# Scaling the attention context in place on ScalarE instead of GpSimd, and placing GpSimd's other work behind the probabilities' subtraction

**Trace summary.** The page is one execution under the profiler, slowest core; times in us unless marked ns, Lnnn a source line. Parts: engine busy times, 40 slices in busy tenths (PEclk is TensorE's granted clock), DMA queues, the critical chain, the costliest instruction groups (busy, mean ns, idle before and its releaser), DMA issues. The chain is left out here.

```text
span 3601.0 us, 84335 instructions
## 1 busy us (share of the span) xinstructions
PE 3476.2 (97%) x27796; PEld 2878.3 (80%) x27796; DVE 2640.7 (73%) x5834; ACT 2385.3 (66%) x4170; POOL 2061.1 (57%) x1830
## 2 busy tenths in 40 slices
PE   5999999999999999999999999978999999999999
PEld 4788888888888888888888888857777777777777
DVE  6787878787877777787878787757666666666664
ACT  3778788777787877778778777764444444444443
POOL 3676777777676767677777767662333333333333
PEclk9999999999999999999999999988999999999999
DMA  4544353444444444435354444331111111111111
GB/s 131 134 120 143 112 146 117 142 120 137 124 136 122 133 130 126 137 117 146 112 144 119 141 118 139 108 108 49 57 60 57 61 56 62 55 63 53 64 52 47
DMA packets 412454, 377.84 MB, mean 105 GB/s; under 512 B 31857, under 2 KB 326897, under 8 KB 412402
## 3 DMA queue, kind: packets, MB, share of 16 engines
q1 hardware_dynamic: 412402, 377.16, 35.0%
HBM read 242.30 MB, written 134.22 MB: 105 GB/s over the span
## 5 line engine op out<-in xcount | busy, mean ns | idle before, releaser
L398 POOL TENSOR_TENSOR probs_lo<-probs,probs_hi 128x512 f16<-128x512 f32 x1024 | 1182.5, 1163 | 587.7 <-ACT probs L457 587.5
L450 ACT ACTIVATE probs_hi<-bank,exp_scale 128x512 f16<-128x512 f32 x1024 | 702.8, 686 | 242.3 <-PE bank L863 229.2
L457 ACT ACTIVATE probs<-bank,exp_scale 128x512 f32<-128x512 f32 x1024 | 705.3, 689 | 85.7 <-POOL probs_lo L398 85.7
L763 DVE TENSOR_REDUCE row_max<-bank 128x2 f32<-128x512 f32 x1024 | 665.5, 682 | 9.0 <-PE bank L904 8.7
L1226 POOL TENSOR_TENSOR tanh_r<-tanh_r,y_sb 128x512 f32<-128x512 f32 x128 | 201.8, 1585 | 598.3 <-DVE tanh_r L1345 594.0
L904 PE MATMUL bank<-k_stack,q_stack 96*128 96x256 f16 x2048 | 397.6, 276 | 8.4 <-DVE row_max L763 6.0
L863 PE MATMUL bank<-q_stack,k_stack 97*128 97x256 f16 x2048 | 394.2, 273 | 2.4 <-DMA q_stack<-max_row 1.5
L885 PE MATMUL bank<-v_sb,probs_hi 128*128 128x65 f16 x2048 | 319.8, 196 | 44.8 <-POOL probs_lo L398 36.7
L1237 ACT ACTIVATE kact<-bank 128x512 f32<-128x512 f32 x128 | 76.6, 598 | 415.6 <-PE bank L1395 415.6
L885 PEld LDWEIGHTS bank<-v_sb,probs_hi 128*128 128x128 f16 x2048 | 196.9, 96 | 179.3 <-issue 77.4
L934 PE MATMUL bank<-ctx_hi,wk_hi 128*128 128x256 f32 x1024 | 311.6, 304 | 10.9 <-POOL ctx_lo L407 10.9
(11 more groups left out here) (166 smaller groups left out, 10711.9 us busy)
## 6 DMA issues: line engine op xcount, KB each, us to landing
k_stack<-parts_dram SPq DMA_DIRECT2D x384, 128.0 KB, 2.8
q_stack<-parts_dram SPq DMA_DIRECT2D x384, 128.0 KB, 2.8
ctx_raw<-in_ctx_t SPq DMA_DIRECT2D x64, 512.0 KB, 4.2
x_sb<-in_x SPq DMA_DIRECT2D x128, 256.0 KB, 3.1
parts_dram<-parts_k SPq DMA_DIRECT2D x128, 256.0 KB, 2.9
parts_dram<-parts_q SPq DMA_DIRECT2D x128, 256.0 KB, 2.5
res<-in_x SPq DMA_DIRECT2D x128, 256.0 KB, 2.8
x_dram<-res SPq DMA_DIRECT2D x128, 256.0 KB, 2.8
```

What stands on the lines that cost most here:

```text
L398: nc.gpsimd.tensor_tensor(probs_lo[u % HALVES][:, :, :], probs[u % 2][:, :, :], probs_hi[u % HALVES][:, :, :], ALU.subtract).then_inc(prob ...
L450: nc.scalar.activation(probs_hi[u % HALVES][:, :, :].rearrange("p a t -> p (a t)"), st_bank[u % 2][:, :], ACT.Exp, scale=exp_scale[:, n % ...
L457: nc.scalar.activation(probs[u % 2][:, :, :].rearrange("p a t -> p (a t)"), st_bank[u % 2][:, :], ACT.Exp, scale=exp_scale[:, n % 2:n % 2 ...
L763: nc.vector.tensor_reduce(row_max[:, u, :], s_bank[u % 2][:, :].rearrange("p (j t) -> p j t", j=T), AX.X, ALU.max).then_inc(max_ready, 1)
```

**Old kernel.**

| what | value |
|---|---|
| time, median of three runs | 3606.65 us |
| time of the profiled execution | 3602.97 us |
| span of the profiled execution | 3601.0 us |
| attention pass | about the first 2350 us; a step takes about 36 us |
| busy from 1000 to 1500 us: PE, weight loads, DVE, ACT, POOL | 492, 416, 392, 399, 356 us of 500 |
| granted TensorE clock there | 1.00 |
| POOL: `probs_lo`, one head | 1.16 us |
| POOL: scaling of half a context | 1.04 us |
| POOL: `ctx_lo`, half a context | 1.29 us |
| POOL: bias, half a sequence | 1.29 us |

**Reference program.**

```
x = x + tanh(g_xattn) * attention(layernorm(x), ctx, ctx)      # softmax(Q K^T / sqrt(32)) V, then Wo
x = x + tanh(g_ffn)   * channel_mix(layernorm(x))              # sigmoid(xr Wr) * (relu(xk Wk)^2 Wv)
```

**Change tried.** ACT writes the scaled context over `ctx_raw` with a second activation right behind the one that writes `ctx_hi`; POOL no longer scales, nor waits for its own scaling. In each slot POOL first subtracts the probabilities of that slot's head, and only then does its context, bias and deviation work.

```diff
             def context_lo(b, n, half):
                 pool.wait_ge(ctx_hi_ready, 2 * b + half + 1)
                 cs = slice(half * C // 2, (half + 1) * C // 2)
-                raw = ctx_raw[n % 2][:, cs, :]
-                nc.gpsimd.tensor_tensor(raw, raw, ctx_scale[:, n % 2:n % 2 + 1].unsqueeze(2).to_broadcast([P, C // 2, S]), ALU.mult).then_inc(ctx_scaled, 1)
-                pool.wait_ge(ctx_scaled, 2 * b + half + 1)
                 nc.gpsimd.tensor_tensor(ctx_lo[n % 2][:, cs, :], ctx_raw[n % 2][:, cs, :],
                                         ctx_hi[n % 2][:, cs, :].bitcast(F32), ALU.subtract).then_inc(ctx_lo_ready, 1)
...
                 for k in range(H):
+                    if has(n - 2):
+                        probs_rest(s - 2, n - 2, k)
                     if k in (9, 12) and has(n + 1):
                         context_lo(s + 1, n + 1, (k - 9) // 3)
                     if k in (10, 14) and has(n - 3):
...
                         nc.gpsimd.tensor_tensor(rstd[:, :], var_eps[:, :], minus_half[:, 0:T], ALU.pow)\
                             .then_inc(rstd_ready, 1)
-                    if has(n - 2):
-                        probs_rest(s - 2, n - 2, k)
...
                 raw, scale = ctx_raw[n % 2][:, cs, :], ctx_scale[:, n % 2:n % 2 + 1]
-                nc.scalar.activation(ctx_hi[n % 2][:, cs, :], raw, ACT.Copy, scale=scale).then_inc(ctx_hi_ready, 1)
+                nc.scalar.activation(ctx_hi[n % 2][:, cs, :], raw, ACT.Copy, scale=scale)
+                nc.scalar.activation(raw, raw, ACT.Copy, scale=scale).then_inc(ctx_hi_ready, 1)
```

More of the change, by code:

```diff
@@ L178, in attention_pass @@
         ctx_hi_ready = sem("ctx_hi_ready")
-        ctx_scaled = sem("ctx_scaled")
         ctx_lo_ready = sem("ctx_lo_ready")
```

**Estimate beforehand.** The prediction took TensorE to bound the attention pass. Ending two waits returns 53 us, times three quarters for ScalarE's delay 40 us, from 3606.65 to 3566 us, range 3546 to 3598 us.

**Outcome.** The edit hardly moved the run time (+0.45%).

| kernel | median of runs, us | ratio to before | 95% interval |
|---|---|---|---|
| before | 3605.53 | | |
| changed | 3622.63 | 1.0045 | 1.0031 to 1.0060 |

The change makes the kernel slower by 17 us. The first thing to ask is in which part of the span. The context of each sequence is loaded once a step, so its loads mark the steps. Here is the row of these loads' address computation in the kernel before, from the view of the tile `ctx_raw` (count: duration in ns, then start of the first and of the last).

A forecast was written before the change was run, and what follows sets the result against it.

The forecast's parts named there:

- TensorE bounds the attention pass: 64 steps of the attention pass: TensorE busy 492 of 500 us, waiting about twice a step for GpSimd's low part of the probabilities.
- Ending them returns at most 53 us: TensorE's two waits on low probabilities: standstills of 0.38 and 0.48 us, 0.86 us a step, over 62 steps.
- The heads of slots 12 to 14 are ready sooner: GpSimd, relieved of two 1.05 us scalings and subtracting first, has these heads ready 1 us or more sooner, exceeding either stall.
- The price: ScalarE: two more activations a step, about 0.72 us each, mostly in idle time; exponentials of slots 9 to 13 come later.
- a quarter of the gain: Deduction from the 53 us for ScalarE's exponentials and VectorE's low part of the queries coming 0.6 to 1.3 us later.
- the worst case: ScalarE's added 1.44 us a step makes TensorE lose 0.5 us a step, 3638 us; slower by over 0.2%: chance 0.13.

**Why the prediction was wrong.**

The change is slower by 17 us (3605.53 to 3622.63 us), where a gain of 40 us was forecast. It has two halves that pull against each other, and each was measured alone: the scaling on ScalarE with GpSimd's old order takes 3544.74 us, a gain of 61 us; the new order with the scaling still on GpSimd takes 3717.24 us, a loss of 112 us. The main cause of the measured outcome is the new order: put on top of the scaling on ScalarE, it costs 3622.63 - 3544.74 = 78 us, more than the 61 us that the scaling brings.

- *TensorE bounds the attention pass, and what it waits for is GpSimd's low part of the probabilities, about twice a step.* Right. With ScalarE's scaling alone these waits are gone and TensorE is busy 499.94 us in a window of 500 us, 492 before.
- *Ending them returns at most 53 us (0.86 us a step).* Too low: the scaling alone gained 61 us. Only two late subtractions were counted, 0.38 and 0.48 us. The one for the head of slot 13, between them, was late too and cost about 0.17 us a step; with it the gaps make 1.03 us, and with the scaling alone the step became 0.96 us shorter.
- *The heads of slots 12 to 14 are ready sooner when their subtraction goes first.* Right as far as it goes: in the changed kernel TensorE's waits on them are gone between 500 and 2200 us.
- *The price is two more activations a step on ScalarE, which delay its exponentials by 0.6 to 1.3 us and take a quarter of the gain.* This is the step that failed: it looked for the price on ScalarE and put the work that is pushed back on GpSimd at nothing. The delay is there: the exponential of slot 12 ended 5.95 us ahead of the step's first scores before the change (0.55 us of that is standstill of TensorE) and 4.61 us ahead with the scaling alone. But by itself it costs TensorE nothing (499.94 of 500 us busy, no wait of a matmul listed). The price lay with the work that was pushed back on GpSimd, and the prediction did not follow it to who reads it. The second bias addition is read by VectorE's residual, which frees the bank that TensorE's transposes of the next `x` need; the reciprocal deviation is read by the normalisation that makes that `x`. Both are due at the start of the next step. In the changed kernel the bias ends 2.43 us after the step's first scores begin; with the scaling alone it ends as they begin. TensorE stands still 1.31 us a step ahead of the transposes, against 1.03 us in all before.
- *In the worst case ScalarE delays the exponentials and the queries, and the time is 3638 us.* The time went to that side, but by another way: between 500 and 2200 us of the changed kernel no wait of TensorE on ScalarE's exponentials or on the queries' split is listed.

How the 78 us come about was measured too. GpSimd takes its instructions in the order of the program, and in the changed kernel it has no idle time from its subtraction for the head of slot 12 until the second bias is done. The Trainium skill (PSUM — Partial Sum Buffer, section Engine vs sequencer instructions) says that the queues of ScalarE, VectorE and GpSimd are strictly first in, first out; the trace agrees, the seven instructions of that chain start in program order. The new order lengthens the chain to 6.87 us, from 4.51 us with the scaling alone: the context's subtraction, about 1.25 us, comes into it, and the subtraction of slot 14, about 1.13 us, now lies ahead of the bias. The context comes into it because GpSimd falls behind in slot 9: there it stands idle for 2.73 us until ScalarE's exponential is done, though the scaled half of the context had been ready for the last 1.22 us of that, and it subtracts the context only after the probabilities of that slot. In the old order it does the context in this wait, and the probabilities follow without a gap.

With the context's subtraction alone put back ahead of that of the probabilities, the kernel took 3574.71 us, so that its place is worth 48 of the 78 us. With the second bias alone put back ahead of the subtraction of slot 14 it took 3613.06 us: the bias is in time, and TensorE waits 0.67 us a step for that subtraction instead. With the bias moved to slots 8 and 10 it took 3605.26 us, because the late reciprocal deviation stood behind the late bias as the next wait, 0.65 us a step at the keys' products; with the deviation ahead of the subtraction as well, 3569.87 us.

These edits are not independent, so their gains do not add up to 78 us. What is shown is that either remedy, a shorter chain or the bias and the deviation ahead of it, brings most of the loss back, 48 and 53 of 78 us. Not shown apart is how much of the loss under the new order rests on ScalarE's delay, since every kernel with that order had either the added activations or the scaling on GpSimd. An estimate from the rows of the changed kernel: the first added activation occupies 0.61 us ahead of the exponential of slot 9 (start to start), and GpSimd idles another 0.23 us ahead of the subtraction of slot 12, so without the added activations the chain could have ended up to 0.84 us sooner, against a standstill of 1.31 us.

**What to carry to other kernels.**

Moving one instruction ahead in an engine's queue moves others back: for each of these, find who reads it and when that reader needs it, also across the step's border, before counting the gain. Work that is ready early belongs ahead of an instruction that has to wait for another engine, so that it fills the wait; behind it, it becomes part of the chain that follows. And a wait that is removed may only uncover the next one on the same data, so two suspects have to be removed together as well as singly.

**What the runs showed that was not expected.**

VectorE's `centre`, an operation on 128x2 elements, takes 1.12 us where it meets GpSimd's subtraction, against 0.16 us at its shortest. View of line 776 in the kernel with the scaling alone (duration in ns, least, median and longest):

```profile
L776 DVE SCALAR_TENSOR_TENSOR centre_a<-mean_var_a,rstd_a x64: 160/481/1061, 26.3 to 2256.7; 128x2 f32<-128x2 f32 x64
```

The median there is 0.48 us; in the changed kernel, as in the kernel before, it is 1.12 us. In the steps that were read it ends with GpSimd's subtraction: from 1046.52 to 1047.64 beside one from 1046.45 to 1047.62 in the changed kernel, where it starts right after the deviation that it waited for, as GpSimd's next subtraction does, and pays some 0.96 us on the way to the normalised `x`. With the scaling alone VectorE comes to it later, and it is shorter but ends with the subtraction again: from 1048.18 to 1048.64 beside one from 1047.45 to 1048.62. The Trainium skill (SBUF — State Buffer, section Who interferes with whom) says that a VectorE instruction with two inputs in SBUF contends with a GpSimd instruction that reads SBUF, and that the second to issue is blocked until the first has finished; the ends of the two agree with it in both steps. No run placed the two apart on purpose, so the block itself is read from the trace and not tested.
